# Padding a 16-row matmul to 128 rows in the mixture layer of a two-layer gated block

## The chip, the cores and the metric

The kernel runs on one core of a Trainium2 chip. The metric is the device time of one execution in microseconds (us), the median of several runs. The core has five engines that run their own instruction streams and meet at semaphores: TensorE (PE in the rows; PEld is its weight load, which has rows of its own), VectorE (DVE), ScalarE (ACT), GpSimd (POOL) and SyncE (SP), which issues most transfers. TensorE holds a stationary operand (the weights, loaded ahead) and streams a moving operand past it, one column after another; the rows of both are the dimension that is summed over.

## The reference

Two layers on x of 8 x 128 tokens x 256. The first is an attention with its own projections, then a mixture of experts; the second is a cross attention and a mixture with a capacity. The change is in the first mixture, L0_ffn: for each token the two best of E = 8 experts by a score, their softmax as weights w, and

```
scores = x @ Wg.T                       # per token, 8 experts
w = softmax of the top 2, 0 elsewhere   # per token, 8 numbers
for e in range(8):
    h = silu(x @ W1[e].T) * (x @ W2[e].T)      # 176 hidden units each
    y = y + w[..., e:e + 1] * (h @ W3[e].T)
```

## The kernel before

The kernel is written out by hand: one instruction stream for each engine, semaphores between them, and SBUF and PSUM places fixed at the top. The order on an engine is the order of its code.

The first layer's attention takes the first 413 us or so. Then the mixture. Its 8 x 176 = 1408 hidden units (`HID`) are computed for all tokens as eleven slices of 128 units (`NJ` = 11), and the 1024 tokens come in two blocks of 512 (`NBLK` = 2, `TB` = 512). So a loop has 22 turns (v), each for one slice j of one block blk. Numbers that have to be exact are split into a high and a low part (`W12H`, `W12L`, `NTH`, `NTL`, `HHH`, `HHL`, `W3H`, `W3L`) and multiplied in three matmuls.

In a turn TensorE does three groups, in this order:
- `inputs(v + 2)` (line L1370): twelve matmuls of 128 rows x 512 columns give x @ W1 and x @ W2 for the slice that comes two turns later.
- `weights(v + 2)` (L1379): one matmul spreads the mixture weights over the slice's hidden units. `SEL` is a selector of 16 rows x 1408 hidden units, with a 1 where row % 8 is the unit's expert; `WTE` has 16 rows x 1024 tokens: rows 0 to 7 are the high parts of w, rows 8 to 15 the low parts. Their product is w of the unit's expert for each token.
- `mixed(v)` (L1388): twelve matmuls of 128 rows x 256 columns multiply the weighted hidden units with W3 and add up in PSUM.

Beside it ScalarE takes the silu (L680) and VectorE multiplies: silu times the second input (`tB`, L1053), then times the spread weights (L1088); ScalarE rounds that to the high part (`HHH`, L695) and VectorE takes the rest (`HHL`, L1094). `mixed(v)` waits for `hh_done` of that turn (and for W3's split), `inputs(u)` waits for `tb_done` of u - 2 (and for W12's split), `weights(u)` waits for `hh_raw` of u - 2. Between the blocks VectorE adds the first block's sum to X (L1072, L1080).

Ahead of the loop stands a chain on VectorE. When the last tile of the attention's output is in X (`res_done`), `tile_stats(1, EARLY)` takes its statistics, GpSimd makes mean and scale of them in seven small steps (L422 to L434), meanwhile VectorE takes the low part of the tokens that are there already (`tokens_low(0)`, L902), then `tile_norms(1)` (L892) normalises the last tile. TensorE transposes it and computes the scores; VectorE picks the best two (`best()`), computes w and puts high and low parts side by side into `w8p`, 16 numbers a token. TensorE transposes `w8p` to PSUM (L1407), VectorE copies the result to `WTE` (L1063), and casts the selector from `selraw` to `SEL` (L1046). `selraw` is loaded by SyncE at `res_done` (L371), ahead of the weights of the second layer and of two experts in the same queue.

Of the kernel before, what the change touches and what calls it, by code (L numbers as in the profile page):

```python
# [4 lines left out]
F32 = mybir.dt.float32  # L5
F32R = mybir.dt.float32r
# [3 lines left out]
ALU = mybir.AluOpType  # L10
# [3 lines left out]
P = 128  # L14
NB, DM = 8, 256
# [15 lines left out]
E0, H0 = 8, 176  # L31
HID = E0 * H0
NJ = HID // P
TB = 512
# [10 lines left out]
def flamingo(nc, x_in, ctxT_in, params_in, wqkv_in, wkvx_in, wproj_in, ident_in, w12_in, w3_in, wg_in, sel_in,  # L45
             table_in, ctx_in, wqkv1_in, gw_in, wiwo_in, out):
    es = ExitStack()
    with es:
        sems = {}

        def sem(name):
            return es.enter_context(nc.semaphore(name))
# [9 lines left out]
        def place(name, shape, dt, at=None):  # L62

            size = 1
            for n in shape[1:]:
                size *= n
            size = (size * (2 if dt in (BF16, U16) else 4) + 31) // 32 * 32
            if at is None:
                at = top[0]
                top[0] += size  # L70
            return nc.alloc_sbuf_tensor_at(name, list(shape), dt, offset=at)
# [5 lines left out]
        ident = place("ident", [P, P], F32)  # L77
        prm = place("prm", [P, NPARAM], F32)
        col, at = {}, 0
# [4 lines left out]
        def param(name, j=None, n=1):  # L84
            a, b = col[name]
            return prm[:, a:b] if j is None else prm[:, a + j:a + j + n]
# [49 lines left out]
        PS = es.enter_context(nc.psum_tensor("PS", [P, 8, 512], F32))  # L136
# [4 lines left out]
        at = region1  # L141
        def over(name, shape, dt=F32):
            nonlocal at
            size = 1
            for n in shape[1:]:
                size *= n
            t = place(name, shape, dt, at=at)
            at += (size * (2 if dt in (BF16, U16) else 4) + 31) // 32 * 32
            return t
# [28 lines left out]
        at = region2 + SLOT  # L178
# [5 lines left out]
        r8 = over("r8", [P, 8, NB])  # L184
        oh8 = over("oh8", [P, 2, NB, 8])
        w8 = over("w8", [P, NB, 8])
        w8p = over("w8p", [P, NB, 2, 8])
        w8h = over("w8h", [P, NB, 8], F32R)
        tri = over("tri", [P, P], BF16)
        ones = over("ones", [P, P], BF16)  # L190
# [4 lines left out]

        NTH = place("NTH", [P, KD, NB * P], F32R, at=slot_rest)
        NTL = place("NTL", [P, KD, NB * P], F32R, at=slot_rest + 4 * KD * NB * P)
        WTE = over("WTE", [16, NB * P], F32R)
        SEL = over("SEL", [16, HID], F32R)
        selraw_at = at  # L200
        sA = over("sA", [P, 2, TB])
        tB = over("tB", [P, 2, TB])
# [2 lines left out]
        W3H = over("W3H", [P, NJ, DM], F32R)  # L205
        W3L = place("W3L", [P, NJ, DM], F32R, at=w3_at)
        assert at <= nc.sbuf_usable_end, at
        selraw = place("selraw", [16, HID], F32, at=selraw_at)

        CTX = place("CTX", [P, NB, DM], F32, at=ctx_at)  # L210
        at = work_at
# [12 lines left out]
        at = work_at  # L224
# [4 lines left out]
        at = slots[3] + SLOT  # L229
# [44 lines left out]
        Z = {n: sem(n) for n in names}  # L274
# [494 lines left out]
        def _(dve):  # L769
            dve.wait_ge(prm_in, 16)  # L770
            nc.vector.reciprocal(rsc[:, :], param("in_scale")).then_inc(rsc_done, 1)
            for t in range(4):
                last = nc.vector.tensor_scalar(wsc[:, KD * t:KD * t + KD], param("in_scale", KD * t, KD),
                                               param("w_scale", t), None, ALU.mult)
# [107 lines left out]
            def tile_stats(u, i):  # L882

                last = nc.vector.bn_stats(st8[:, i], XN[:, i, 0:DM] if u >= FIRST_N3 else X[:, i, :])
                if i == PARTS[u][-1]:
                    last.then_inc(st_done, 1)

            def tile_norms(u):
                dve.wait_ge(ln_rstd, LATER + u + 1)
                for i in PARTS[u]:  # L890
                    src, dst = (XN[:, i, 0:DM], XN[:, i, DM:2 * DM]) if u >= FIRST_N3 else (X[:, i, :], N[:, i])
                    nc.vector.tensor_scalar(dst, src, sm8[:, MEAN, i:i + 1], sm8[:, RSTD, i:i + 1],  # L892
                                            ALU.subtract, ALU.mult).then_inc(ln_done, 1)

            tt = nc.vector.tensor_tensor

            def tokens_low(u):

                t0, t1 = PARTS[u][0], PARTS[u][-1] + 1
                dve.wait_ge(Z["nt_raw"], u + 1)  # L900
                dve.wait_ge(Z["nt_hi"], u + 1)
                tt(NTL[:, :, P * t0:P * t1], NT[:, :, P * t0:P * t1], NTH[:, :, P * t0:P * t1].bitcast(F32),  # L902
                   ALU.subtract).then_inc(Z["nt_lo"], 1)
# [87 lines left out]
            def after(name):  # L991
                return routing, counts[name]
# [21 lines left out]
            dve.wait_ge(res_done, NB)  # L1014
            tile_stats(1, EARLY)
            tokens_low(0)
            tile_norms(1)
            tokens_low(1)
            best()
# [4 lines left out]
            for c in range(2):  # L1024
                last = tt(oh8[:, c], over_tiles(tcol["iota_e"]), bc(ixf[:, :, c], [P, NB, 8]), ALU.is_equal)
# [9 lines left out]
            for c in range(2):  # L1035
                last = tt(oh8[:, c], oh8[:, c], bc(r8[:, 3 + c], [P, NB, 8]), ALU.mult)
# [3 lines left out]
            dve.wait_ge(*after("w_done"))  # L1040
            nc.vector.tensor_copy(w8h[:, :, :], w8[:, :, :]).then_inc(*step_of("w_hi"))
            dve.wait_ge(*after("w_hi"))
            nc.vector.tensor_copy(w8p[:, :, 0], w8h[:, :, :].bitcast(F32))
            tt(w8p[:, :, 1], w8[:, :, :], w8h[:, :, :].bitcast(F32), ALU.subtract).then_inc(Z["w_parts"], 1)
            dve.wait_ge(Z["sel_in_s"], 16)
            nc.vector.tensor_copy(SEL[:, :], selraw[:, :]).then_inc(Z["sel_done"], 1)  # L1046

# [12 lines left out]
            times_silu(1)  # L1060
            dve.wait_ge(Z["w_T"], 1)
            for h in range(2):
                last = nc.vector.tensor_copy(WTE[:, TB * h:TB * h + TB], PS[0:16, 5 + h])  # L1063
            last.then_inc(Z["w_te"], 1)
            dve.wait_ge(gate_done, 1)

# [157 lines left out]
        def _(pe):  # L1224
# [3 lines left out]
            for k in range(KD):  # L1228
                last = nc.tensor.transpose(pTk[:, 256 + P * k:256 + P * k + P], n2[:, P * k:P * k + P], ident[:, :])
# [67 lines left out]
            def gate_scores(i, W):  # L1297

                bank = 7 if W is GW and CHUNKS[1][0] <= i < CHUNKS[1][1] else 4
                for k in range(KD):  # L1300
                    last = mm(PS[:, bank, 8 * i:8 * i + 8], NT[:, k, P * i:P * i + P], W[:, k],
                              start=(k == 0), stop=(k == KD - 1))
                if W is GW:
                    if i + 1 in [t1 for _, t1 in CHUNKS]:
                        last.then_inc(Z["gates"], 1)
                elif i == NB - 1:
                    last.then_inc(Z["scores_done"], 1)
# [67 lines left out]
            def weights(v, blk, j):  # L1375

                if v >= 2:
                    pe.wait_ge(Z["hh_raw"], v - 1)
                mm(PS[:, 4 + v % 2], SEL[:, P * j:P * j + P], WTE[:, TB * blk:TB * blk + TB], start=True, stop=True)\  # L1379
                    .then_inc(Z["wt_done"], 1)  # L1380
# [23 lines left out]
                inputs(v, 0, v)  # L1404
            pe.wait_ge(Z["w_parts"], 1)
            for i in range(NB):
                last = nc.tensor.transpose(PS[0:16, 5 + i // 4, P * (i % 4):P * (i % 4) + P],  # L1407
                                           w8p[:, i].rearrange("p a e -> p (a e)"), ident[:, :])
            last.then_inc(Z["w_T"], 1)
            inputs(2, 0, 2)  # L1410
            pe.wait_ge(Z["w_te"], 1)
# [217 lines left out]
```

## Time and profile before

| | us |
|---|---|
| median of 3 runs | 686.32 (684.98 to 687.38) |
| profiled execution | 683.75 |
| its span on the core | 681.9 |
| TensorE busy | 600.5 (88% of the span) |
| VectorE busy | 495.8 (73%) |
| ScalarE busy | 466.5 (68%) |
| GpSimd busy | 387.0 (57%) |

The span is the time from the first to the last instruction of the program; the rest of the profiled execution's time lies around it. A busy share is a mean over stages that have different limits. The loop of the mixture lies between 437 and 535 us of the span. A matmul row has the start, the modelled duration, and the shapes: "16\*128 16x512" is a load of 16 rows by 128 columns and a moving operand of 16 rows by 512. Matmuls are pipelined and their durations overlap, so the pace is read from the distance between starts. "idle before" in brackets is the time for which the engine had nothing to do ahead of a row and what ended it; "issue" there means that it waited for nothing that the profile shows.

### The profile page before, as it was taken

The page shows a single profiled execution, that of the slowest core. Times are in us where ns is not written, and L with a number is a line of the kernel's source. Part 1 is how long each engine was busy: PE and PEld are TensorE (multiplying, and loading weights), DVE is VectorE, ACT ScalarE, POOL GpSimd, SP SyncE. Part 2 cuts the span into 40 slices and gives each one's busy share as a digit, 9 for nine tenths or more (in the row PEclk, how much of TensorE's full clock was granted, in tenths as well). Part 3 has the DMA queues.
Part 4 walks back from the last instruction along what each step waited for, and adds up shares of the span by engine and source line. Part 5 has one row for each costly group of instructions (what it writes and reads, how often), then busy time and mean ns, then how long its engine had stood idle before and what let it go on. Part 6 is the DMA issues. An engine that isn't in the chain of part 4 may idle for free.

```text
span 681.9 us, 13447 instructions
## 1 busy us (share of the span) xinstructions
PE 600.5 (88%) x4105; PEld 537.6 (79%) x4105; DVE 495.8 (73%) x1490; ACT 466.5 (68%) x1450; POOL 387.0 (57%) x758
## 2 busy tenths in 40 slices
PE   0778999999999999999999865899999885199995
PEld 0567889999989999999999755587878675199995
DVE  5899999999999999999999976754554676200111
ACT  5798999999999999999999973532222462122221
POOL 2589988888878878887777616800100134712222
PEclk9989999999999999999999996999999998589998
DMA  8852000000000000000004206550000570481000
GB/s 306 315 82 44 1 1 2 1 2 2 1 1 2 1 1 2 2 1 1 1 2 170 103 0 255 170 180 1 1 0 1 209 316 32 127 232 59 17 18 16
DMA packets 17480, 45.74 MB, mean 67 GB/s; under 512 B 2519, under 2 KB 11299, under 8 KB 14977
## 3 DMA queue, kind: packets, MB, share of 16 engines
q1 hardware_dynamic: 15296, 39.63, 16.5%
q0 software_dynamic: 2112, 5.25, 3.3%
q8 instruction: 34, 0.56, 0.3%
q14 instruction: 38, 0.30, 0.1%
HBM read 40.13 MB, written 7.10 MB: 69 GB/s over the span
## 4 chain that ended last, share of the span: by engine, by line
PE 45%; DVE 28%; POOL 16%; issue 6%; ACT 3%; DMA 1%; POOLq 0%; DVEq 0%; SPq 0%; ACTq 0%
PE PS L1370 8%; PE PS L1520 6%; DVE heads L857 5%; PE PS L1388 5%; PE PS L1531 5%; DVE st L850 5%; POOL sm L434 5%; PE PS L1243 4%; PE PS L1246 3%; PE PS L1270 3%; DVE nmax L844 2%; PE PS L1284 2%; PE PS L1262 2%; PE PS L1293 2%; DVE prob L863 1%
## 5 line engine op out<-in xcount | busy, mean ns | idle before, releaser
L434 POOL TENSOR_TENSOR sm<-sm,consts 128x6 f32<-128x6 f32 (+3 forms) x76 | 119.9, 1577 | 6.0
L422 POOL TENSOR_TENSOR sm<-st 128x6 f32<-128x6 f32 (+3 forms) x76 | 19.1, 251 | 171.9 <-DVE st L1080 92.4
L1243 PE MATMUL PS<-WL,XQ 128*128 128x256 f32 x384 | 100.8, 298 | 10.8 <-DVE WL L835 8.5
L561 ACT ACTIVATE prob<-PS,nmax 128x128 f32<-128x128 f32 x256 | 96.6, 468 | 7.8 <-DVE nmax L844 7.5
L1243 PE MATMUL PS<-WH,XQ 128*128 128x256 f32 x384 | 95.5, 284 | 0.0
L857 DVE TENSOR_SCALAR heads<-heads,sm 128x128 f32<-128x128 f32 x320 | 90.4, 351 | 1.2 <-POOL sm L434 1.0
L1243 PEld LDWEIGHTS PS<-WL,XQ 128*128 128x128 f32 x384 | 73.8, 192 | 12.7 <-issue 8.8
L850 DVE BATCH_NORM_STATS2 st<-heads 128x6 f32<-128x128 f32 x384 | 80.2, 277 | 3.8 <-ACT heads L549 2.7
L595 ACT ACTIVATE CAT<-PS,rsm 128x128 bf16<-128x128 f32 x256 | 79.0, 473 | 3.4 <-PE PS L1284 3.0
L1243 PEld LDWEIGHTS PS<-WH,XQ 128*128 128x128 f32 x384 | 74.1, 193 | 0.0
L561 ACT ACTIVATION_READ_ACCUMULATOR prob<-PS,nmax 128x1 f32 x256 | 72.9, 308 | 0.0
L1270 PE MATMUL PS<-KT,QT 128*128 128x128 f32 x512 | 68.8, 278 | 3.0 <-ACT prob L561 3.0
L569 ACT ACTIVATE QT<-PS,qaff 128x256 f32<-128x256 f32 x128 | 69.8, 638 | 1.2 <-PE PS L1262 1.1
L1214 DVE SCALAR_TENSOR_TENSOR FO<-PS,DIN,DX 80x256 f32<-80x256 f32 x16 | 7.0, 475 | 84.1 <-PE PS L1540 84.1
L1284 PE MATMUL PS<-PT,V 128*128 128x256 f32 x256 | 66.1, 381 | 1.6 <-ACT PT L602 1.6
L1246 PE MATMUL PS<-WX,CTXT 128*128 128x256 f32 x256 | 66.6, 383 | 0.0
L1270 PEld LDWEIGHTS PS<-KT,QT 128*128 128x128 f32 x512 | 63.0, 194 | 3.8 <-issue 3.8
L442 POOL TENSOR_SCALAR heads<-heads,sm 128x128 f32<-128x128 f32 x64 | 58.2, 909 | 6.9
L1262 PE MATMUL PS<-ident,heads 128*128 128x128 f32 x384 | 53.2, 275 | 5.9 <-DVE heads L857 5.8
L577 ACT ACTIVATE KT<-PS,prm 128x128 f32<-128x128 f32 x128 | 57.0, 545 | 0.0
L1262 PEld LDWEIGHTS PS<-ident,heads 128*128 128x128 f32 x384 | 44.9, 141 | 14.3 <-DVE heads L857 9.6
L522 POOL DMA_INDIRECT out<-FO,DIN x16 | 14.6, 912 | 63.8 <-DVE FO L1214 61.4
(195 smaller groups left out, 1564.9 us busy)
## 6 DMA issues: line engine op xcount, KB each, us to landing
WI<-wiwo SPq DMA_DIRECT2D x8, 1024.0 KB, 9.0
WO<-wiwo SPq DMA_DIRECT2D x8, 1024.0 KB, 10.9
wraw<-wqkv SPq DMA_DIRECT2D x7, 768.0 KB, 9.7
W<-w SPq DMA_DIRECT2D x3, 1408.0 KB, 8.1
WX<-wkvx SPq DMA_DIRECT2D x8, 256.0 KB, 10.2
WP<-wproj POOLq DMA_DIRECT2D x4, 512.0 KB, 5.3
ein<-zeros SPq DMA_DIRECT2D x16, 80.6 KB, 1.9
eres<-zeros SPq DMA_DIRECT2D x16, 80.0 KB, 1.9
```

The costliest lines, as they stand in the source:

```text
L434: tt(rows(8, 1), rows(9, 1), const(0, 1), ALU.pow).then_inc(hrstd, 1)
L442: nc.gpsimd.tensor_scalar(head(u, 5), head(u, 5), sm[:, r, MEAN, 5:6], sm[:, r, RSTD, 5:6], ALU.subtract, ALU.mult).then_inc(norm5_done, 1)
L561: last = nc.scalar.activation(prob[:, g % 2, j], pS[:, j], ACT.Exp, bias=nmax[:, g % 2, j:j + 1], accum_out=psum_[:, g % 2, j:j + 1])
L569: last = nc.scalar.activation(QT[:, g % 2, 2 * j:2 * j + 2].rearrange("p j s -> p (j s)"), pTq[:, 256 * j:256 * j + 256], ACT.Identity, sc ...
L595: last = nc.scalar.activation(CAT[:, q % 3, u % 2, j], pO[:, j], ACT.Identity, scale=rsm[:, 4 * g + j:4 * g + j + 1])
L850: last = nc.vector.bn_stats(st[:, g % 2, i], head(u, i))
L857: last = nc.vector.tensor_scalar(head(u, i), head(u, i), sm[:, g % 2, MEAN, i:i + 1], sm[:, g % 2, RSTD, i:i + 1], ALU.subtract, ALU.mult)
L1243: mm(pP[:, at // 512, at % 512:at % 512 + 256], XQ[:, b % 2, t, k], W[:, g, k, at:at + 256], start=(k == 0 and W is WL), stop=(k == KD - 1 ...
L1246: last = mm(pP[:, 1, 256:512], CTXT[:, b, k], WX[:, g, k], start=(k == 0), stop=(k == KD - 1))
L1262: last = nc.tensor.transpose(dst, head(u, i), ident[:, :])
L1270: last = mm(pS[:, j], QT[:, g % 2, j], KT[:, g % 2, j // 2], start=True, stop=True)
L1284: last = mm(pO[:, 2 * j:2 * j + 2], V[:, g // 2, j, g % 2], PT[:, g % 2, 2 * j:2 * j + 2], start=True, stop=True)
```

## The change

`SEL`, `selraw`, `WTE` and `w8p` get 128 rows (of `w8p`: 128 numbers a token) for 16. Rows 16 to 127 are zero: those of the selector are loaded as zeros, those of the weights come from a memset of `w8p` that VectorE does once. So the one matmul of `weights` has 128 rows for 16, the transposes of `w8p` have 128 columns for 16, the cast of `SEL` and the copies to `WTE` run over 128 partitions for 16, and the selector's transfer has 704 KB for 88. All that is placed behind `w8p` in SBUF moves up by 3584 bytes a partition. Lines from 1017 on count one higher after the change.

```
-        w8p = over("w8p", [P, NB, 2, 8])
+        w8p = over("w8p", [P, NB, P])
...
-        WTE = over("WTE", [16, NB * P], F32R)
-        SEL = over("SEL", [16, HID], F32R)
+        WTE = over("WTE", [P, NB * P], F32R)
+        SEL = over("SEL", [P, HID], F32R)
...
-        selraw = place("selraw", [16, HID], F32, at=selraw_at)
+        selraw = place("selraw", [P, HID], F32, at=selraw_at)
...
             tokens_low(0)
+            nc.vector.memset(w8p[:, :, 2 * E0:], 0.0)
             tile_norms(1)
...
-            nc.vector.tensor_copy(w8p[:, :, 0], w8h[:, :, :].bitcast(F32))
-            tt(w8p[:, :, 1], w8[:, :, :], w8h[:, :, :].bitcast(F32), ALU.subtract).then_inc(Z["w_parts"], 1)
+            nc.vector.tensor_copy(w8p[:, :, 0:E0], w8h[:, :, :].bitcast(F32))
+            tt(w8p[:, :, E0:2 * E0], w8[:, :, :], w8h[:, :, :].bitcast(F32), ALU.subtract).then_inc(Z["w_parts"], 1)
...
-                last = nc.vector.tensor_copy(WTE[:, TB * h:TB * h + TB], PS[0:16, 5 + h])
+                last = nc.vector.tensor_copy(WTE[:, TB * h:TB * h + TB], PS[:, 5 + h])
...
-                last = nc.tensor.transpose(PS[0:16, 5 + i // 4, P * (i % 4):P * (i % 4) + P],
-                                           w8p[:, i].rearrange("p a e -> p (a e)"), ident[:, :])
+                last = nc.tensor.transpose(PS[:, 5 + i // 4, P * (i % 4):P * (i % 4) + P], w8p[:, i],
+                                           ident[:, :])
...
-    expert_of = (np.arange(HID)[None, :] // H0 == np.arange(16)[:, None] % E0).astype(np.float32)
+    expert_of = np.zeros((P, HID), np.float32)
+    expert_of[:16] = np.arange(HID)[None, :] // H0 == np.arange(16)[:, None] % E0
```

The matmul itself, `mm(PS[:, 4 + v % 2], SEL[:, P * j:P * j + P], WTE[:, TB * blk:TB * blk + TB], ...)`, is not edited; it takes its rows from the shapes of `SEL` and `WTE`.

One instruction is new. On VectorE, ahead of the loop, where it stands between the low part of the first seven tiles' tokens (`NTL`) and the norm of the last tile (`N`):

```order
 L884 BN_STATS st_55<-X 128x6
 L902 TENSOR_TENSOR NTL<-NT,NTH 128x2x896
+L1017 MEMSET w8p 128x8x112
 L892 TENSOR_SCALAR N<-X,sm_56 128x256
 L902 TENSOR_TENSOR NTL<-NT,NTH 128x2x128
```

Nothing else on VectorE changes its place. On SyncE the queue keeps its order too; the selector's transfer, ahead of the second layer's weights `WQ1` and of `CTX`, has another size:

```order
 L369 DMA W_89<-w 128x2816
-L371 DMA selraw<-sel 16x1408
+L371 DMA selraw<-sel 128x1408
 L372 DMA WQ_125<-wqkv 128x384
 L373 DMA CTX<-ctx 128x8x256
```

What moved there is the amount alone: 112 rows more. TensorE, ScalarE and GpSimd have their instructions in the same order as before.

## Rows read from the trace of the kernel before

**Rows 1.** The page's chain that ended last, share of the span by line

```profile
PE PS L1370 8%; PE PS L1520 6%; DVE heads L857 5%; PE PS L1388 5%; PE PS L1531 5%; DVE st L850 5%; POOL sm L434 5%; PE PS L1243 4%; PE PS L1246 3%; PE PS L1270 3%; DVE nmax L844 2%; PE PS L1284 2%; PE PS L1262 2%; PE PS L1293 2%; DVE prob L863 1%
```

**Rows 2.** The chain in a stretch of the loop, by line; pieces can reach over its edges

```profile
by line: PE PS L1370 52.2%; PE PS L1388 39.8%; PE PS L1379 12.2%
```

**Rows 3.** Loop, by stage: length; PE, PEld, DVE, ACT, POOL busy; clock, DMA share, GB/s

```profile
445.00:490.00 45.00, 45.00 (x234) 35.61 (x234) 20.01 (x32) 11.60 (x20) 0.00 (x0) 1.00 0.19 61
```

**Rows 4.** TensorE in order of time, one turn: start us, duration us, instruction

```profile
477.28 0.28 PE L1388 MATMUL PS<-W3H,HHL 128*128 128x256 f32 x1
...
478.47 0.28 PE L1388 MATMUL PS<-W3H,HHH 128*128 128x256 f32 x1
478.59 0.40 PE L1370 MATMUL PS<-NTH,W12L 128*128 128x512 f32 x1
...
481.11 0.39 PE L1370 MATMUL PS<-NTH,W12H 128*128 128x512 f32 x1
481.43 0.50 PE L1379 MATMUL PS<-WTE,SEL 16*128 16x512 f32 x1
481.86 0.39 PE L1388 MATMUL PS<-W3L,HHH 128*128 128x256 f32 x1
482.08 0.28 PE L1388 MATMUL PS<-W3H,HHL 128*128 128x256 f32 x1
```

**Rows 5.** The weight loads of the same turn

```profile
478.47 0.19 PEld L1370 LDWEIGHTS PS<-NTH,W12L 128*128 128x128 f32 x1
...
481.43 0.18 PEld L1379 LDWEIGHTS PS<-WTE,SEL 16*128 16x128 f32 x1 [0.35 <-issue]
481.86 0.19 PEld L1388 LDWEIGHTS PS<-W3L,HHH 128*128 128x128 f32 x1 [0.25 <-issue]
```

**Rows 6.** The head of the loop: two loads together, VectorE's HHL, the second L1388 group

```profile
437.31 0.29 PEld L1379 LDWEIGHTS PS<-WTE,SEL 16*128 16x128 f32 x2 [1.51 <-DVE WTE L1063]
...
441.94 1.09 DVE L1094 TENSOR_TENSOR HHL<-tB,HHH 128x512 fp32r<-128x512 f32 x1 [0.70 <-ACT HHH L695]
...
443.41 0.39 PE L1388 MATMUL PS<-W3L,HHH 128*128 128x256 f32 x1
```

**Rows 7.** Line L1379 from 445 to 531 us: durations min/median/max in ns

```profile
L1379 PE MATMUL PS<-WTE,SEL x18: 497/497/497, 447.8 to 529.5; 16*128 16x512 f32 x18
```

**Rows 8.** VectorE between the two blocks

```profile
488.41 1.66 DVE L1072 SCALAR_TENSOR_TENSOR X<-PS,gate,X 128x256 f32<-128x256 f32 x4 [4.83 <-PE PS L1388]
...
491.90 0.67 DVE L1053 TENSOR_TENSOR tB<-sA,PS 128x512 f32<-128x512 f32 x1
```

**Rows 9.** VectorE and GpSimd ahead of the loop, and a memset further on

```profile
413.98 2.01 DVE L902 TENSOR_TENSOR NTL<-NT,NTH 128x1792 fp32r<-128x1792 f32 x1
...
417.89 1.34 DVE L892 TENSOR_SCALAR N<-X,sm 128x256 f32<-128x256 f32 x1 [1.91 <-POOL sm L434]
...
414.14 1.90 POOL L422 TENSOR_TENSOR sm<-st 128x1 f32<-128x1 f32 x1 [15.70 <-DVE st L884]
...
432.04 0.27 DVE L1057 MEMSET zeros<- 128x257 f32 x1
```

**Rows 10.** The selector's transfer and those behind it; its cast, WTE's copies, TensorE's wait

```profile
413.62 0.34 SPq L371 DMA_DIRECT2D selraw<-sel  x1
...
selraw<-sel SPq DMA_DIRECT2D x1, 88.0 KB, 2.4
...
WO<-wiwo SPq DMA_DIRECT2D x2, 1024.0 KB, 11.5
...
430.89 0.88 DVE L1046 CAST SEL<-selraw 16x1408 fp32r<-16x1408 f32 x1
...
435.99 1.27 DVE L1063 CAST WTE<-PS 16x512 fp32r<-16x512 f32 x2
...
433.26 0.47 PE L1370 MATMUL PS<-NTH,W12L 128*128 128x512 f32 x1 [1.19 <-DVE tB L1053]
```

**Rows 11.** Four us ahead of the loop; columns as in rows 3

```profile
420.00:424.00 4.00, 4.00 (x15) 3.66 (x16) 2.10 (x20) 0.66 (x2) 4.00 (x5) 0.50 1.01 424
```

## The prediction

> **What bounds the kernel now.** I read the chain of waits first, by line, to see which engine sets the end; then the table by stage; then the instructions of TensorE and of its weight loads in order of time through one turn of the loop that the change touches. The page's chain already has the two big lines of the loop, L1370 and L1388, on it [rows 1]. In a stretch inside the loop the whole chain is L1370, L1388 and L1379, so nothing but TensorE sets its pace [rows 2], and in the stage's table TensorE is busy for 45.00 of 45.00 us at a clock of 1.00, which is 2.4 GHz, while VectorE has 20.01 and ScalarE 11.60 us of work [rows 3]. Every time saved on TensorE there comes off the end; VectorE has 25 us of room in those 45.
>
> One turn is twelve L1370 (512 columns, 128 rows), one L1379 (512 columns, 16 rows), twelve L1388 (256 columns, 128 rows). What the reader is to see is the distance from one start to the next [rows 4]:
> - L1370 to L1370: from 478.59 to 481.11 are 11 steps, 2.52 / 11 = 0.229 us.
> - L1388 to L1388: from 477.28 to 478.47 are 10 steps, 1.19 / 10 = 0.119 us.
> - last L1370 to L1379: 481.11 to 481.43, 0.32 us.
> - L1379 to the first L1388: 481.43 to 481.86, 0.43 us, though it moves no more columns than an L1370.
> - first to second L1388: 481.86 to 482.08, 0.22 us.
>
> The loads tell why. Where L1388 gives way to L1370, the load of the next weights starts at 478.47, beside the last L1388, 0.12 us ahead of its matmul at 478.59. At L1379 the load starts at 481.43, with its own matmul, after 0.35 us in which the loader did nothing and waited for nothing that the trace names; at the next L1388 again, 481.86, after 0.25 us [rows 5]. So a load isn't started ahead where the rows of the weights go from 128 to 16 or from 16 to 128. Two L1379 in a row stand at the loop's head, and there both loads end within 0.29 us, the second while the first matmul runs [rows 6]: 16 rows by themselves don't stop the loader, the change between two heights does.
>
> **The change, part by part.** The padded L1379 has 128 rows, the height of its neighbours. I take it that it then behaves as a thirteenth L1370: 0.229 into it, 0.229 out of it, 0.119 from first to second L1388. Per turn: (0.32 + 0.43 + 0.22) - (0.229 + 0.229 + 0.119) = 0.97 - 0.577 = 0.393 us. Of the 22 L1379, 18 stand in the regular part, all with the same 497 ns [rows 7]: 18 x 0.393 = 7.07 us.
>
> The other four are at the head. The first two wait for WTE and are followed by an L1370; what they gain is used up behind them, since the second L1388 group can't start before VectorE's HHL, which ends at 441.94 + 1.09 = 443.03. Now that group starts at 443.41 [rows 6]; with some 0.07 us from VectorE to TensorE, 443.1. So all four together give 0.3 us (bounds: 0, if VectorE's chain slips, and 4 x 0.393 = 1.6).
>
> In the middle, where the first block's sum is added to X, TensorE's slack gets thin. VectorE starts that at 488.41, just behind the last L1388 of the block, and ends its next L1053 at 491.90 + 0.67 = 492.57 [rows 8]. TensorE needs that L1053 for the inputs group one turn later. A turn will be 13 x 0.229 + 12 x 0.119 = 4.41 us; the next L1370 starts 0.28 - 0.12 = 0.16 us ahead of that last end, so TensorE comes there at 488.41 - 0.16 + 4.41 = 492.66, with its load wanted 0.12 earlier. I take 0.1 us as lost (0 to 0.3).
>
> Added work ahead of the loop, which lies on the path since the chain passes through VectorE there:
> - The memset of 128 x 896 on VectorE. The nearest row is a memset of 257 elements in 0.27 us; by proportion 0.94 us. It is queued behind L902, which ends at 415.99, and ahead of L892, before which VectorE idles 1.91 us for GpSimd's statistics [rows 9]. So it is hidden, cost 0. The cover fails if it holds GpSimd up: its first step took 1.90 us and ended as L902 did. L902 reads two tensors and a memset reads none, so I take 0; the upper end is 0.95 us, the lower 0.
> - The selector's transfer grows from 88 to 704 KB. It is issued at 413.62 and wanted at 430.89 by the cast to SEL. It takes 2.4 us now; the slowest of those issued behind it, 1024 KB, takes 11.5 [rows 10]. Even by that it lands at 425.1. Cost 0 at both ends. Those queued behind it on SP (L1's weights, CTX, two experts) move back by 616 / 1024 of such a transfer at most, 7 us; the first user of any stands behind the loop.
> - The cast of SEL (0.88 us for 1408 elements of a row) and the two copies of WTE (1.27 us) keep their elements per row and get 128 rows for 16. An operation of 128 x 512 that reads the same memory takes 0.67 us [rows 8], a copy 1.27 / 2 = 0.64. I take 0; the bounds are -0.1 and, if the cast went at WTE's rate (1408 / 512 x 0.64 = 1.76), +0.9.
> - The eight transposes of w8p get 128 columns of weights for 16. They stand in front of the L1370 at 433.26, where TensorE idles 1.19 us for VectorE's L1053 [rows 10]. Cost 0, up to that slack.
>
> Sum: -7.07 - 0.3 + 0.1 + 0 = -7.3 us. The profiled execution, 683.75 us (a span of 681.9 and 1.85 around it), would become 676.5. It ran 2.6 us under the median of the runs shown, so I set the difference off against the median: 686.3 - 7.3 = **679.0 us**.
>
> **A rule of the skill against it.** The rows show loads of 128 rows that run beside matmuls of 128 rows [rows 5]. The Trainium skill, "TensorE: Matmul & The Clock Gate", section "Part 3: Packing small matmuls — row/col tiling", says that a weight load overlaps matmuls in flight only when the two use different strips of the array's rows. By that rule a padded L1379 shares its strips with both neighbours as before, no load moves ahead, and the sum is 0. "TensorEngine Tiling (Array Packing)", section "Key Properties", of the same skill says that a change of tiling mode drains the engine; by that one the three gaps go and the sum is the one above. The trace agrees with the second: the overlap of equal heights is in nearly every row of the loop.
>
> **The rivals.**
> 1. Nothing goes. What stops the loads may be the semaphores that L1379 and the first L1388 wait for and not the rows, or any load behind a matmul on the same rows of the array may be held. The first of the two rules of the skill leads here too. For it: both loads do stand behind waits. Against it: the first L1370 of a group follows waits as well, and its load at 478.47 was early. Time 686.3, or 687.3 with the memset's 0.95.
> 2. A part goes. Only the load at the entry and the one behind come forward, and L1379 keeps 0.43 us to itself. For it: the 0.43 is what one instruction shows, and no 128-row instruction of these operands exists to compare. Against it: L1370 streams as many columns in 0.229. Gain 18 x (0.393 - 0.20) = 3.5, and 0.2 at the head: 682.6.
> 3. Slower, by the clock. Ahead of the loop TensorE ran 4.00 of 4.00 us busy and yet at 0.50 of its clock, 1.2 GHz [rows 11]. If the memset moves TensorE's start there, the rise may come later and reach into the loop. Each us of loop at half clock costs 0.5 us. To eat the 7.3 and lose 2 more it takes 9.3 / 0.5 = 18.6 us of loop at 1.2 GHz; at 25 us the time is 686.3 - 7.3 + 12.5 = 691.5. Against it: the loop runs at 1.00 throughout [rows 3], with 0.4 us less idle in each turn after the change.
>
> **How the numbers follow.** The forecast has a chance of 0.80, rival 2 has 0.07, rival 1 has 0.09, rival 3 has 0.04. The forecast's own range is 677.0 to 681.0: 1.3 + 0.1 us better at the head and in the middle, or the memset's 0.95 and half a cast of 0.9 worse, with about half a us of what the runs scatter. The range of 8 in 10 takes in rival 2 and reaches down by the scatter of the median: 676.5 to 683.0. A measurement of this kernel can tell about 0.3%, 2.1 us. Faster by more than that are the forecast and most of rival 2: 0.86. Within it: rival 1 and the rest of rival 2, 0.10. Slower: rival 3, 0.04.
>
> **What would show it.** Right: in the changed profile L1380, the old L1379, comes about 0.23 us after the last L1371 and is followed after 0.23 by the first L1389; loads that start before their matmul on both sides; a turn of 4.41 us for 4.81; the memset inside VectorE's idle time, with GpSimd's small steps behind it still 0.2 us. Wrong: a turn that stays at 4.81 (rival 1) or near 4.6 (rival 2), a granted clock under 1.00 in the loop (rival 3), or TensorE waiting there for VectorE in turn after turn, which would make VectorE the bound.

## The result, and the profile after

| | before | after |
|---|---|---|
| median, us | 685.65 (4 executions, 684.07 to 687.38) | 675.41 (4, 674.90 to 676.05) |
| ratio of the times | 1 | 0.9851, 95% interval 0.9824 to 0.9878 |
| profiled execution, us | 683.75 | 675.37 |
| its span, us | 681.9 | 673.6 |

The change makes the kernel faster, by 10.2 us between these medians where 7.3 were forecast; 675.4 lies under the range of 676.5 to 683.0. The two spans differ by 8.3. The loop is what was forecast, as the rest of this section shows; where the other us come from is the subject of the experiments.

One turn of the loop on TensorE after the change, as [rows 4] have it before (L1380 was L1379, L1371 was L1370, L1389 was L1388; start us, duration us, instruction):

```profile
474.11 0.39 PE L1380 MATMUL PS<-WTE,SEL 128*128 128x512 f32 x1
474.34 0.28 PE L1389 MATMUL PS<-W3L,HHH 128*128 128x256 f32 x1
474.45 0.28 PE L1389 MATMUL PS<-W3H,HHL 128*128 128x256 f32 x1
...
478.29 0.39 PE L1371 MATMUL PS<-NTH,W12H 128*128 128x512 f32 x1
478.52 0.39 PE L1380 MATMUL PS<-WTE,SEL 128*128 128x512 f32 x1
```

The turn is 478.52 - 474.11 = 4.41 us for 4.81. Into L1380 it is 0.23 us, out of it 0.23, from first to second L1389 0.11: the forecast had 0.229, 0.229 and 0.119. The weight loads of the same place, as [rows 5]:

```profile
478.29 0.19 PEld L1380 LDWEIGHTS PS<-WTE,SEL 128*128 128x128 f32 x1
478.52 0.19 PEld L1389 LDWEIGHTS PS<-W3L,HHH 128*128 128x128 f32 x1
```

Both start beside the matmul that stands ahead of them, 0.22 to 0.23 us before their own, and the idle time in brackets is gone. The whole loop, from the first matmul of `weights` to the last of `mixed`, can be read from the first and last start of a line: before, L1379 starts first at 437.3 and L1388 starts last at 535.1, 97.8 us apart:

```profile
L1379 PE MATMUL PS<-WTE,SEL x22: 392/497/497, 437.3 to 529.5; 16*128 16x512 f32 x22
...
L1388 PE MATMUL PS<-W3H,HHH x88: 279/283/288, 441.7 to 535.1; 128*128 128x256 f32 x88
```

After:

```profile
L1380 PE MATMUL PS<-WTE,SEL x22: 389/389/500, 437.6 to 522.8; 128*128 128x512 f32 x22
...
L1389 PE MATMUL PS<-W3H,HHH x88: 278/283/288, 441.4 to 528.1; 128*128 128x256 f32 x88
```

528.1 - 437.6 = 90.5 us. The loop is 7.3 us shorter. It starts 0.3 us later in the second profile, so its end comes 7.0 us earlier. The rest of the 8.3 us between the spans lies in the experts' stage of the second layer, whose first matmuls before are

```profile
L1520 PE MATMUL PS<-DT,WI x256: 299/299/633, 595.6 to 668.3; 128*128 128x160 f32 x128
```

and after run from 588.6 to 659.9 (as L1521, shown with the experiments): they start 7.0 us earlier and take 71.3 us for 72.7, from first to last start. The granted clock was 0.50 for the first 6.0 us of them before and for the first 3.2 after (0.80 on average from 600 to 604, 0.53 from 588 to 592); half of the 2.8 us between these is the 1.4.

VectorE and GpSimd ahead of it, and the selector's transfer, as [rows 9, 10]:

```profile
416.75 0.81 DVE L1017 MEMSET w8p<- 128x896 f32 x1
418.53 1.34 DVE L892 TENSOR_SCALAR N<-X,sm 128x256 f32<-128x256 f32 x1 [0.97 <-POOL sm L434]
431.14 0.89 DVE L1047 CAST SEL<-selraw 128x1408 fp32r<-128x1408 f32 x1
436.26 1.28 DVE L1064 CAST WTE<-PS 128x512 fp32r<-128x512 f32 x2
...
416.63 0.19 POOL L423 TENSOR_TENSOR sm<-st 128x2 f32<-128x2 f32 x1
...
selraw<-sel SPq DMA_DIRECT2D x1, 704.0 KB, 4.2
```

The memset takes 0.81 us and VectorE still idles 0.97 us behind it; GpSimd's small step runs beside it in 0.19 us. The cast takes 0.89 us for 0.88, the copies 1.28 for 1.27, the transfer 4.2 us, long before it is wanted. The 0.3 us by which the loop starts later are not the padding's: L977, ahead of all of it, already started 0.6 us later (413.75 for 413.11). No cost of the padding shows on the path.

### The profile page after: what moved, and what is told of

Its sections match the earlier page's. It is cut to its first block, busy times and chain, and to the rows that moved or that the text cites. A ratio compares the mean times of both kernels' runs of the same rounds, so it can differ in the third digit from the quotient of the medians.

```text
span 673.6 us, 13448 instructions
## 1 busy us (share of the span) xinstructions
PE 591.6 (88%) x4105; PEld 538.0 (80%) x4105; DVE 497.1 (74%) x1491; ACT 466.4 (69%) x1450; POOL 388.3 (58%) x758
## 4 chain that ended last, share of the span: by engine, by line
PE 48%; DVE 25%; POOL 15%; issue 6%; ACT 3%; DMA 1%; POOLq 0%; DVEq 0%; SPq 0%; ACTq 0%
PE PS L1371 7%; PE PS L1244 6%; PE PS L1521 5%; PE PS L1532 5%; POOL sm L434 5%; PE PS L1389 5%; DVE heads L857 4%; DVE st L850 4%; PE PS L1247 3%; PE PS L1271 3%; PE PS L1285 3%; PE PS L1263 2%; DVE nmax L844 2%; PE PS L1294 2%; PE PS L1278 2%
## 5 line engine op out<-in xcount | busy, mean ns | idle before, releaser
L1244 PEld LDWEIGHTS PS<-WL,XQ 128*128 128x128 f32 x384 | 73.8, 192 | 12.9 <-issue 9.1
## 6 DMA issues: line engine op xcount, KB each, us to landing
WX<-wkvx SPq DMA_DIRECT2D x8, 256.0 KB, 10.2
```

What stands on the lines that cost most here:

```text
L1244: mm(pP[:, at // 512, at % 512:at % 512 + 256], XQ[:, b % 2, t, k], W[:, g, k, at:at + 256], start=(k == 0 and W is WL), stop=(k == KD - 1 ...
```

## The experiments

"Before" and "after" in the table are the two kernels of this case. Each comparison has its own executions of the kernel before beside it.

| kernel | median, us | before beside it, us | ratio (95%) | turn, us |
|---|---|---|---|---|
| before again | 684.46 | 684.88 | 0.9992 (0.9982 to 1.0003) | 4.81 |
| after, matmul of 16 rows | 684.67 | 684.88 | 1.0003 (0.9989 to 1.0016) | 4.81 |
| after, matmul of 64 rows | 684.64 | 684.88 | 0.9998 (0.9986 to 1.0010) | 4.79 |
| after, matmul of 96 rows | 677.68 | 684.88 | 0.9904 (0.9886 to 0.9922) | 4.45 |
| after again | 676.94 | 683.64 | 0.9897 (0.9881 to 0.9913) | 4.41 |
| before, 26 matmuls ahead of the experts | 684.31 | 683.64 | 1.0012 (1.0003 to 1.0021) | |
| after, 26 matmuls ahead of the experts | 677.20 | 683.64 | 0.9906 (0.9891 to 0.9921) | |
| before, two 16-row matmuls a turn | 696.54 | 683.64 | 1.0194 (1.0179 to 1.0210) | 5.46 |
| before, 13 matmuls ahead of the experts | 682.55 | 683.40 | 0.9987 (0.9971 to 1.0003) | |
| after, 13 matmuls ahead of the experts | 674.73 | 683.40 | 0.9873 (0.9852 to 0.9894) | |
| after, third time | 676.39 | 683.40 | 0.9886 (0.9865 to 0.9906) | 4.41 |
| after, two 128-row matmuls a turn | 680.34 | 683.56 | 0.9950 (0.9935 to 0.9966) | 4.63 |

**Both kernels once more.** No edit.

> The kernel before once more, to see how its executions differ among themselves and to have a second profile of it. The changed kernel gained 7.0 us up to the end of the loop and 1.3 us in the experts' stage between the two profiles, 8.4 in all, but 10.2 us between the medians. Theory 1 (the execution profiled before was a good one, and 2.6 us under its median is scatter of the kernel before): the executions spread over some 3 us, 684 to 687.5, median 685.5 to 686.5; a second profile has a turn of 4.81 us in the loop and differs from the first outside the loop, by the stretch in which the experts' matmuls run at 1.2 GHz or by GpSimd's and VectorE's stalls in the attention. Theory 2 (the medians differ by the draw of the chip): the median here is within 0.5 us of 684 and the difference to the changed kernel is 8.4 us.

> The changed kernel once more, against many executions of the kernel before on the same chip (its median there was 684.9 over 29 executions, spread 682.3 to 686.5). Theory 1 (the gain is the loop's 7.3 us; the rest of the 10.2 between the two first medians was scatter, of the clock's rise in the experts' stage and of few executions): the median is 676.5 to 677.6, a ratio of 0.988 to 0.989. Theory 2 (there is a second lasting gain of some 2 to 3 us): the median is 674.5 to 675.5, a ratio of 0.985.

> The changed kernel a third time, beside the two above. Its first median was 675.4 and its second 676.9, with the kernel before at 685.7 and 683.6. Theory 1: a ratio of 0.989 to 0.990, a difference of 6.8 to 7.6 us, and single executions between 674.5 and 678.5, the profiled one with the end of its loop near 528.1 and a rest that is longer by half the time for which the clock is at 0.5 behind it. Theory 2: a ratio of 0.985 again.

The kernel before has medians of 684.9, 683.6, 683.4 and 683.6 us in the four comparisons, over 69 executions in all that reach from 682.3 to 686.5. The changed kernel has 676.9 and 676.4. The ratios make 683.6 x 0.0103 = 7.0 us (5.9 to 8.1) and 683.4 x 0.0114 = 7.8 us (6.4 to 9.2). In the last two texts theory 1 holds but for small misses (ratios of 0.9897 and 0.9886 where 0.988 to 0.989 and 0.989 to 0.990 were expected) and theory 2 doesn't: both comparisons have the loop's 7.3 us in them, and the 10.2 us (8.4 to 12.1) of the first don't come back. In the first text neither theory holds whole. The median of 684.46 lies under theory 1's 685.5 to 686.5 and within theory 2's half a us of 684, so the execution profiled before, 683.75, was not a good one; but the two comparisons on one chip, with 684.9 and 683.6, lie further apart than the last three, on three chips, so the draw of the chip isn't shown either.

Two profiles of the same changed kernel show what scatters. The first execution, by stage (length; busy time of PE, PEld, DVE, ACT, POOL; granted clock, DMA share, GB/s), and the start times of the experts' first matmuls:

```profile
526.00:538.00 12.00, 8.87 (x53) 6.92 (x51) 8.90 (x27) 6.30 (x19) 2.22 (x7) 1.00 0.72 280
592.00:596.00 4.00, 4.00 (x34) 4.00 (x33) 0.00 (x0) 1.91 (x4) 0.97 (x1) 1.00 0.42 152
...
537.36 0.55 DVE L1177 TENSOR_TENSOR pr<-PS,table 128x384 f32<-128x384 f32 x1
...
L1521 PE MATMUL PS<-DT,WI x256: 299/299/633, 588.6 to 659.9; 128*128 128x160 f32 x128
```

The execution profiled in the second comparison, 678.28 us:

```profile
526.00:538.00 12.00, 9.42 (x47) 7.61 (x46) 8.38 (x25) 6.01 (x18) 2.22 (x7) 0.87 0.71 276
592.00:596.00 4.00, 4.00 (x16) 4.00 (x16) 0.00 (x0) 0.57 (x1) 2.03 (x3) 0.50 0.83 260
...
538.73 0.56 DVE L1177 TENSOR_TENSOR pr<-PS,table 128x384 f32<-128x384 f32 x1 [1.28 <-PE PS L1480]
...
L1389 PE MATMUL PS<-W3H,HHH x88: 279/283/287, 441.4 to 528.1; 128*128 128x256 f32 x88
...
L1521 PE MATMUL PS<-DT,WI x256: 299/299/633, 590.0 to 662.9; 128*128 128x160 f32 x128
```

Both end the loop at 528.1. Behind it the second has a stretch at half clock (0.87 between 526 and 538). Up to 537.1 VectorE's instructions start at the same times in both; then the second one's L1177 waits for TensorE and comes 538.73 - 537.36 = 1.4 us late, and so do the experts, 590.0 - 588.6. There it runs at 0.50 on to 596, where the first is at 1.00 from 592, and its experts take 662.9 - 590.0 = 72.9 us for 71.3. 1.4 + 1.6 = 3.0 us, and the spans differ by 676.5 - 673.6 = 2.9. So one and the same program scatters by about 3 us through the clock behind the loop. The other executions go the same way: of the 17 of the kernel before in the third comparison, the five with a mean clock of 0.959 took 685.1 to 685.9 us, the twelve with 0.961 to 0.967 took 682.5 to 684.3.

**What height of the weights holds the loads.** The changed kernel with all its padding, but the loop's matmul takes the first 16, 64 or 96 rows:

```
-                mm(PS[:, 4 + v % 2], SEL[:, P * j:P * j + P], WTE[:, TB * blk:TB * blk + TB], start=True, stop=True)\
+                mm(PS[:, 4 + v % 2], SEL[0:16, P * j:P * j + P], WTE[0:16, TB * blk:TB * blk + TB], start=True, stop=True)\
```

> The changed kernel, padding and memset and long transfer and all, but the matmul of the loop takes the first 16 rows of SEL and WTE. Theory H (the height of the weights against that of the neighbours holds the loads): the turn is 4.81 us again, L1380 to the first L1389 0.43 us, and the time is that of the kernel before, 685 to 687, plus 0 to 0.5 for what the padding costs ahead of the loop. Rival P (the other places in SBUF or the other timing ahead of the loop made it): the turn stays at 4.41 and the time at 675.5.

> The changed kernel with a matmul of 64 rows in the loop. Theory H with two or more heights below 128: 64 rows are another height than 128 and the loads are held as with 16; turn 4.81 us, time 685 to 687. Rival S (only weights of up to 32 rows are loaded in another way): turn 4.41 us, time 675.5. Rival R (the wait grows with the rows that are missing): a turn between, 4.41 + 0.40 x 64 / 112 = 4.64, time about 680.5.

> The changed kernel with a matmul of 96 rows. In both traces the transposes of 80 rows in the experts' stage have their loads ahead of time beside matmuls of 128 rows. Theory H, with everything over 64 rows counted as full height: turn 4.41 us, time 675.5. Rival E (any unequal number of rows holds the loads): turn 4.81 us, time 685 to 687. Rival R (the wait grows with the rows that are missing): 4.41 + 0.40 x 32 / 112 = 4.52 us, time about 678.

With 16 rows the whole gain is gone (the rest of the padding is worth nothing: 684.67 against 684.88), so rival P falls. With 64 rows too; TensorE and its loads:

```profile
461.60 0.39 PE L1371 MATMUL PS<-NTH,W12H 128*128 128x512 f32 x1
461.92 0.50 PE L1380 MATMUL PS<-WTE,SEL 64*128 64x512 f32 x1
462.35 0.38 PE L1389 MATMUL PS<-W3L,HHH 128*128 128x256 f32 x1
462.57 0.28 PE L1389 MATMUL PS<-W3H,HHL 128*128 128x256 f32 x1
...
461.92 0.18 PEld L1380 LDWEIGHTS PS<-WTE,SEL 64*128 64x128 f32 x1 [0.35 <-issue]
462.35 0.19 PEld L1389 LDWEIGHTS PS<-W3L,HHH 128*128 128x128 f32 x1 [0.25 <-issue]
```

0.32, 0.43, 0.22 us and the idle loader, as with 16 rows (there the four matmuls start at 462.59, 462.91, 463.34 and 463.56). With 96 rows:

```profile
461.43 0.39 PE L1371 MATMUL PS<-NTH,W12H 128*128 128x512 f32 x1
461.66 0.40 PE L1380 MATMUL PS<-WTE,SEL 96*128 96x512 f32 x1
461.89 0.28 PE L1389 MATMUL PS<-W3L,HHH 128*128 128x256 f32 x1
462.01 0.28 PE L1389 MATMUL PS<-W3H,HHL 128*128 128x256 f32 x1
...
461.44 0.19 PEld L1380 LDWEIGHTS PS<-WTE,SEL 96*128 96x128 f32 x1
461.66 0.19 PEld L1389 LDWEIGHTS PS<-W3L,HHH 128*128 128x128 f32 x1
```

0.23, 0.23, 0.12 us, and the loads early: 96 rows count as 128. It isn't the number of missing rows (rival R fits neither 64 nor 96), nor any inequality (rival E), nor weights of up to 32 rows alone (rival S, which had 4.41 us for 64). The turn with 96 rows is 4.45 us and not 4.41; most of the 0.04 us lies between the twelve L1371, 2.56 us from first to last start for 2.52, and is not explained.

**The suspected cost doubled.** One more matmul of SEL and WTE in the middle of the inputs group, in 19 turns, with no wait in front; in the kernel before it has 16 rows, in the changed one 128:

```
                             n += 1
+                    if which == 0 and v >= 3:
+                        mm(PS[:, 2 + v % 2], SEL[:, P * j:P * j + P], WTE[:, TB * blk:TB * blk + TB], start=True, stop=True)
                 last.then_inc(Z["ab_done"], 1)
```

> The kernel before with one more matmul of 16 rows x 512 columns in each of 19 turns, in the middle of the inputs group, between two matmuls of 128 rows, written to a place that the next matmul overwrites. No wait stands in front of it. Theory H (each change of height costs): it takes 0.32 in, 0.32 out and 0.33 behind for 2 x 0.228 now, so 0.51 us more a turn, 9.8 us in all, 694.7. Rival W (only loads behind a wait are held): it costs its own 0.229 us, 4.4 us in all, 689.2.

> The changed kernel with one more matmul of SEL and WTE in each of 19 turns, in the middle of the inputs group as in the kernel with the doubled 16-row matmul, but with 128 rows. Theory H: it costs its columns alone, 0.228 us a turn; turn 4.407 + 0.228 = 4.635 us, 19 x 0.228 = 4.3 us in all, 680 to 681 where the changed kernel has 676.4. The doubled 16-row matmul cost 0.65 us a turn and 12.9 in all, so 8.1 to 8.6 us of that would be the change of height. Rival X (any matmul put between the two halves of the inputs group costs 0.65, for its place and not for its height): turn 5.06 us, 688.8.

With 16 rows (L1374 is the added one):

```profile
479.89 0.39 PE L1370 MATMUL PS<-NTH,W12H 128*128 128x512 f32 x1
480.21 0.50 PE L1374 MATMUL PS<-WTE,SEL 16*128 16x512 f32 x1
480.64 0.50 PE L1370 MATMUL PS<-NTH,W12L 128*128 128x512 f32 x1
480.98 0.39 PE L1370 MATMUL PS<-NTL,W12H 128*128 128x512 f32 x1
```

With 128 rows (L1375):

```profile
471.47 0.39 PE L1371 MATMUL PS<-NTH,W12H 128*128 128x512 f32 x1
471.70 0.39 PE L1375 MATMUL PS<-WTE,SEL 128*128 128x512 f32 x1
471.93 0.39 PE L1371 MATMUL PS<-NTH,W12L 128*128 128x512 f32 x1
472.15 0.39 PE L1371 MATMUL PS<-NTL,W12H 128*128 128x512 f32 x1
```

With 16 rows the three steps are 0.32 + 0.43 + 0.34 = 1.09 us, with 128 rows 0.23 + 0.23 + 0.22 = 0.68. The turn grows by 5.46 - 4.81 = 0.65 us with 16 rows and by 4.63 - 4.41 = 0.22 with 128, and the time by 12.9 us (696.54 - 683.64) and by 3.4 to 3.9 (680.34 against 676.9 and 676.4). Theory H had 0.51 us a turn and 9.8 us in all for the first; it took 0.32 us for the step out of the 16-row matmul, which is 0.43. The rival W, that waits hold the loads, falls: no wait stands there. Rival X, that the place costs and not the height, falls by the 128 rows in the same place.

**The clock ahead of the experts' stage.** Matmuls whose result is not used, on TensorE while it waits for the experts' tokens, 20 and 6 in the first pair, 10 and 3 in the second:

```
+            def warm(n):
+                for _ in range(n):
+                    mm(PS[:, 7, 0:DM], ident[:, :], WI[1][:, 0, 0:DM], start=True, stop=True)
+
+            pe.wait_ge(wiwo_in_s[1], 64)
+            warm(20)
+            pe.wait_ge(scattered, 16 * NB)
+            warm(6)
```

> The kernel before with 26 more matmuls of 256 columns on TensorE while it waits for the experts' tokens, so that it isn't idle ahead of the experts' stage; their result is not used. In the profile before the experts' matmuls ran 6.0 us at 1.2 GHz. Theory C (the start of the experts' stage at half clock lies on the path): TensorE runs at 1.00 from the first L1520 on, and the time is 2.5 to 3 us shorter, 681.9 to 682.4. Rival N (that time is hidden by the transfers of the experts' weights or by the stores at the end): no change, 684.9. Rival O (the added matmuls end too late): slower by up to 2 us.

> The changed kernel with the same 26 matmuls. In its profile the experts' matmuls ran 3.2 us at 1.2 GHz. Theory C: the experts' stage runs at 1.00 from its start and the time is 1.6 to 3 us shorter than that of the changed kernel. If the difference between the two kernels comes from the loop alone, this kernel and the kernel before with the same matmuls differ by 7.0 to 7.6 us; if the changed kernel's first median had a gain from the clock in it, the difference is smaller here than between the two without the matmuls.

> The kernel before with 13 added matmuls of 256 columns for 26, so that they end ahead of the arrival of the experts' tokens: with 26 they ended at 598.96 where the tokens had come near 595. Theory C (what the experts' stage loses at 1.2 GHz lies on the path, 6.0 us x 0.5 = 3.0 in the two profiles of the kernel before): the stage runs at 1.00 from its first matmul and the time is 2 to 3 us under that of the kernel before, its executions closer together than 682.3 to 684.8. Rival N (the stage's slow start is hidden): no change.

> The changed kernel with the same 13 added matmuls. Its two profiles lost 3.2 x 0.5 = 1.6 and 6.2 x 0.5 = 3.1 us at 1.2 GHz in the experts' stage. Theory C: 1.6 to 3 us under the changed kernel, 674 or so where the kernel before has 683.6. Theory 1 (the change is worth the loop's 7.0 to 7.3 us and the rest of the first difference was the clock): this kernel and the kernel before with the same matmuls differ by 6.8 to 7.5 us. Theory 2 (a second lasting gain): they differ by 9 to 10.

The first pair did as its rival O says. In the kernel before (L1504 are the added ones, twice as many instructions as matmuls; L1518 is what waited for the tokens):

```profile
585.25 13.88 PE L1504 MATMUL PS<-WI,ident 128*128 128x256 f32 x52
598.96 0.44 PE L1518 MATMUL PS<-ident,DIN 80*128 80x80 f32 x4
```

They ran on until 599, and the tokens had to wait. With 13, in the changed kernel:

```profile
584.88 1.56 PE L1505 MATMUL PS<-WI,ident 128*128 128x256 f32 x6 [1.17 <-DMA ein<-XN,idx]
587.64 0.50 PE L1519 MATMUL PS<-ident,DIN 80*128 80x80 f32 x4 [1.20 <-DMA DIN<-ein]
...
587.00:591.00 4.00, 2.84 (x21) 2.68 (x22) 0.00 (x0) 2.12 (x3) 3.04 (x4) 1.00 1.00 252
```

TensorE now waits for the tokens again, and the clock is 1.00 from the experts' first matmul. The medians fall by 683.40 - 682.55 = 0.9 us in the kernel before and by 676.39 - 674.73 = 1.7 in the changed one, less than the 2 to 3 us of theory C for the first. The trace of the kernel before with 13 shows where the rest went:

```profile
595.17 4.61 PE L1529 MATMUL PS<-DT,WI 128*128 128x160 f32 x32 [0.53 <-ACT DT L745]
...
601.67 0.50 PE L1518 MATMUL PS<-ident,DIN 80*128 80x80 f32 x4 [1.89 <-DMA DIN<-ein]
```

The first 32 matmuls of the experts take 4.61 us for 7.53 without the added ones, 2.9 less, but then TensorE waits 1.89 us for the transfer of the next tokens: about 1 us is left. Rival N had the gain hidden by transfers too, though by others. Neither gain is certain: the one interval holds 1 (0.9971 to 1.0003), the other (0.9852 to 0.9894) overlaps that of the changed kernel beside it (0.9865 to 0.9906). The executions did not come closer together: 680.7 to 685.2 in the kernel before. Among themselves the second pair differ by 682.55 - 674.73 = 7.8 us, the first by 684.31 - 677.20 = 7.1, nearer to the loop's 7.3 (theory 1) than to 9 or 10 (theory 2). The changed kernel with 13 added matmuls has the lowest median of all, 674.73 us.

## Why the prediction was right and where it failed

- **The mechanism.** Right. A load isn't started ahead where the height of the weights changes; the two runs with 16 and 64 rows and the doubled matmul show it, and rule out the waits (rival 1); the 0.23 us out of L1380 in the changed profile rule out a cost that stays with L1380 itself (rival 2). The Trainium skill, "TensorEngine Tiling (Array Packing)", section "Key Properties", has the engine drain when the tiling mode changes; its section "Tiling Modes" lists 32, 64 and 128 rows. The traces agree with both, since a turn with 64 rows takes 0.38 us more than with 128 and 96 rows lose nothing of that kind. The other rule of the Trainium skill weighed ahead of the result ("TensorE: Matmul & The Clock Gate", "Part 3: Packing small matmuls — row/col tiling"), that a load overlaps only matmuls on other strips of rows, is not what these runs show: the loads of L1380 and of the first L1389 at 478.29 and 478.52 both start beside a matmul on the same 128 rows.
- **The regular part.** 18 x 0.393 = 7.07 us was forecast; the turn went from 4.81 to 4.41, 0.40, so 7.2.
- **The head.** 0.3 us was forecast from the end of VectorE's HHL. Before, the second L1388 group starts 443.41 - 437.32 = 6.09 us after the loop's first matmul. After, it is 443.38 - 437.59 = 5.79 us, so 0.30 came off, and the loop waits there for HHL as forecast:

```profile
437.59 0.74 PE L1380 MATMUL PS<-WTE,SEL 128*128 128x512 f32 x2 [1.07 <-DVE WTE L1064]
...
443.38 0.39 PE L1389 MATMUL PS<-W3L,HHH 128*128 128x256 f32 x1 [0.43 <-DVE HHL L1095]
```

- **The middle.** 0.1 us was forecast as lost. The first block's L1054 ends at 488.28 + 0.67 = 488.95, and TensorE's next inputs group comes late:

```profile
488.87 0.28 PE L1389 MATMUL PS<-W3H,HHH 128*128 128x256 f32 x1
489.09 0.47 PE L1371 MATMUL PS<-NTH,W12L 128*128 128x512 f32 x1
489.40 0.39 PE L1371 MATMUL PS<-NTL,W12H 128*128 128x512 f32 x1
...
488.28 0.67 DVE L1054 TENSOR_TENSOR tB<-sA,PS 128x512 f32<-128x512 f32 x1
```

  0.22 us for 0.12 and 0.31 for 0.23: 0.18 us lost. Sum of the loop: 97.8 - 90.5 = 7.3 us, as forecast.
- **The padding's own cost.** 0 was forecast and the run with 16 rows shows it.
- **The clock (rival 3).** It didn't touch the loop, which runs at 1.00. Behind the loop it did what was not looked at: it moved the rest of the program by about 3 us between two executions of the changed kernel.
- **The step that failed** is the last of the sum: "It ran 2.6 us under the median of the runs shown, so I set the difference off against the median", with "about half a us of what the runs scatter". Three executions had a median of 686.3; later ones had 683.4 to 684.9, so the profiled execution, 683.75, was an ordinary one and the median of three a high draw: the term was 1.4 to 2.9 us too large. On the other side the first four executions of the changed kernel, 675.4, were a low draw against 676.9 and 676.4. The forecast off the profiled execution's own time, 676.5, would have been 0.1 and 0.4 us from the later medians. So of the 3.6 us between 679.0 and 675.4 this offset makes 2.6; about 1 is the clock in the experts' stage, 1.4 us less the 0.3 by which the second loop started later, for which the sum had no term. The range was too narrow for it: it allowed half a us of scatter, where the 69 later executions of the kernel before reach over 4.2 us and the medians of both kernels over more than one.
- **What stays open.** Why the first four executions of the kernel before were slow is not known: no trace, clock or chip of theirs is on record. 687.38 lies above all 69 later ones, and the intervals of the first and the second comparison don't overlap (0.9824 to 0.9878, 0.9881 to 0.9913), so a high draw is a name for it and not a cause. That it was the clock behind the loop is possible by the profiles above and not shown; that the first comparison ran on another chip is not excluded.

## What to carry to other kernels

In a stream of matmuls on TensorE, read the distance between starts on both sides of every matmul whose weights have fewer rows than its neighbours: one such matmul among 128-row ones cost 0.40 us a turn here with 16 rows and 0.38 with 64, into and out of it together, and 96 rows cost 0.04; the zero rows that make up the height showed no cost. Set a gain off against several medians, not one, and ask what in the rest of the program can scatter: here the granted clock in stages where TensorE waits for others (busy for 8.87 of 12.00 us behind the loop).

## What the runs showed of the hardware that was not expected

- Weights of 64 rows hold the loads like 16; 96 rows don't, nor do the 80 of the experts' tokens: the loads of L1510 in the changed kernel start at 603.45, its matmuls at 603.59, beside matmuls of 128 rows. A loop with 96 rows had turns of 4.45 us for 4.41 with 128.
- One program, with its loop ending at the same 528.1 us, had spans of 673.6 and 676.5 us, by where the clock stood at 1.2 GHz behind it.
- The fp32 matmuls that were added have two instructions each in the trace, 52 for 26.
